# Moving some reciprocal deviations of the layer norms from GpSimd's power to ScalarE's logarithm and exponential

**Profile.** The page is one execution under the profiler, slowest core; times in us unless marked ns, Lnnn a source line. Parts: engine busy times, 40 slices in busy tenths (PEclk is TensorE's granted clock), DMA queues, the critical chain, the costliest instruction groups (busy, mean ns, idle before and its releaser), DMA issues.

```text
span 236.0 us, 4727 instructions; the slowest of 8 cores (235.6 to 236.0 us)
## 1 busy us (share of the span) xinstructions
PE 219.7 (93%) x1714; PEld 170.0 (72%) x1714; DVE 189.1 (80%) x452; ACT 163.1 (69%) x298; POOL 24.6 (10%) x55
## 2 busy tenths in 40 slices
PE   6888999999999899899997999999999999989992
PEld 6643433445464498699994799988888888779991
DVE  2698999998989988899998999750695734799866
ACT  2248988899956376689966689956404323789993
POOL 2510013000001023000031000220000000000053
PEclk9999999999999999999999999999999999999999
DMA  6998366023500000000000000000000000000003
GB/s 129 257 336 258 115 185 174 1 88 92 181 0 3 1 3 0 0 3 0 3 3 0 0 3 0 3 3 0 3 0 0 1 3 0 0 0 3 1 3 89
DMA packets 4759, 11.46 MB, mean 49 GB/s; under 512 B 384, under 2 KB 2432, under 8 KB 4608
## 3 DMA queue, kind: packets, MB, share of 16 engines
q1 hardware_dynamic: 4736, 11.15, 15.9%
HBM read 10.63 MB, written 0.52 MB: 47 GB/s over the span
## 4 chain that ended last, share of the span: by engine, by line
PE 60%; DVE 16%; ACT 12%; issue 9%; DMA 1%; POOL 1%; DVEq 0%; ACTq 0%; POOLq 0%; SPq 0%
PE psum L960 12%; PE psum L618 6%; PE psum L1296 5%; PE psum L639 4%; ACT att_wt L1381 4%; DVE gat_y L319 4%; PE psum L592 3%; PE psum L791 3%; PE psum L1319 3%; PE psum L1324 3%; PE psum L630 3%; ACT gat_pr L500 2%; DVE gat_t L346 2%; PE psum L986 2%; PE psum L250 2%
## 5 line engine op out<-in xcount | busy, mean ns | idle before, releaser
L1503 DVE SCALAR_TENSOR_TENSOR att_wt<-att_wt,clip_high 128x1024 f32<-128x1024 f32 x32 | 37.7, 1217 | 1.7 <-ACT att_wt L1381 1.5
L1381 ACT ACTIVATE att_wt<-psum,bounds 128x1024 f32<-128x1024 f32 x32 | 33.9, 1114 | 5.3 <-PE psum L1296 5.2
L346 DVE CUSTOM_DVE_ANT_0 gat_t<-gat_y,gat_s2quarter 128x1024 f32<-128x1024 f32 x24 | 29.4, 1226 | 3.5 <-ACT gat_pr L500 0.5
L960 PE MATMUL psum<-fc_H,clip_high 128*128 128x257 f32 x128 | 29.5, 380 | 0.0
L960 PEld LDWEIGHTS psum<-fc_H,clip_high 128*128 128x128 f32 x128 | 23.7, 190 | 3.2 <-issue 0.2
L319 DVE SCALAR_TENSOR_TENSOR gat_y<-gat_s2row,gat_H,nbias 128x1024 f32<-128x1024 f32 (+1 forms) x20 | 21.2, 1059 | 0.9 <-ACT gat_s2row L300 0.9
L500 ACT ACTIVATE gat_pr<-gat_t,gat_minus_max 128x1024 f32<-128x1024 f32 x16 | 18.4, 1148 | 3.2 <-DVE gat_minus_max L346 3.2
L1296 PE MATMUL psum<-att_qT,att_kT 32*128 32x256 f32 (+1 forms) x192 | 18.3, 480 | 0.8 <-ACT att_wt L1381 0.7
L141 POOL TENSOR_TENSOR ln_rstd<-ln_var_eps,minus_half 128x2 f32<-128x2 f32 (+1 forms) x13 | 10.3, 792 | 79.7 <-DVE ln_var_eps L128 79.7
L592 PE MATMUL psum<-ident,gat_pr 128*128 128x128 f32 x128 | 16.8, 274 | 1.3 <-ACT gat_pr L500 1.3
L904 ACT ACTIVATE fc_ev<-psum,fc_rden 128x256 f32<-128x256 f32 x8 | 3.8, 474 | 20.3 <-DVE fc_rden L852 20.3
(11 more groups left out here) (180 smaller groups left out, 423.2 us busy)
## 6 DMA issues: line engine op xcount, KB each, us to landing
adj<-in_adjT SPq DMA_DIRECT2D x8, 512.0 KB, 6.8
adj<-in_adj SPq DMA_DIRECT2D x8, 512.0 KB, 3.8
later<-in_later SPq DMA_DIRECT2D x1, 1418.5 KB, 13.0
x<-in_x SPq DMA_DIRECT2D x2, 256.0 KB, 3.7
out_x<-x SPq DMA_DIRECT2D x4, 128.0 KB, 1.8
first<-in_first SPq DMA_DIRECT2D x1, 257.0 KB, 5.8
```

Of the source, the lines that this page charges most:

```text
L346: dve.tensor_tensor_reduce(self.m["t"][:, t % 2, :], self.m["y"][:, t % 2, :], self.m["s2quarter"][:], -STEEP, HIGHEST, ALU.add, ALU.min, ...
L960: last = pe.matmul(self.acc(t), self.prT[:, j, t * P:(t + 1) * P], self.H[:, j, 2:W2 + 3], start=(j == 0), stop=(j == NT - 1))
L1381: act.activation(self.wt[:, u % WT_RING, 2 * p:2 * p + 2, :], self.scores[:, 2 * p:2 * p + 2, :], ACT.Exp, bias=self.w["minus_clip"][:], s ...
L1503: dve.scalar_tensor_tensor(out=wt, in0=wt, scalar=LOWEST_WEIGHT, in1=high, op0=ALU.max, op1=ALU.min).then_inc(self.wt_made, 1)
```

**Old kernel.**

- time, median of 3 runs: 238.46 us (237.94 to 260.23)
- the profiled execution: time, span: 237.76 us, 236.0 us
- PE busy: 219.7 us, 93%
- DVE busy: 189.1 us, 80%
- ACT busy: 163.1 us, 69%
- POOL busy: 24.6 us, 10%
- L141 on POOL for the four norms: 13 instructions, 10.3 us
- L141 on POOL for `z_norm`: 3 instructions, 696 to 1017 ns each

**Task.**

```python
def _layernorm(x, axis=-1, eps=1e-05):
    m = jnp.mean(x, axis=axis, keepdims=True)
    v = jnp.var(x, axis=axis, keepdims=True)
    return (x - m) / jnp.sqrt(v + eps)
...
    h = jnp.maximum(_layernorm(x), 0.0)        # norm 0
    x = x + attention(h, adj)                  # clipped chunked softmax, 4 heads; a layer norm at its end
    h = jnp.maximum(_layernorm(x), 0.0)        # norm 1
    x = x + gat_elu(h, adj)                    # masked graph attention
    h = jnp.maximum(_layernorm(x), 0.0)        # norm 2
    x = x + gat_plain(h, adj)                  # masked graph attention
    h = jnp.maximum(_layernorm(x), 0.0)        # norm 3
    x = x + dense_then_masked_gat(h, adj)
```

**Change tried.** Reciprocal deviations of chosen tiles are made by ACT as exp(-0.5 ln(variance + epsilon)): both halves of norm 0, the last two tiles of `z_norm`, of norm 1 and of norm 2. For these tiles DVE no longer adds epsilon (it is ACT's bias) and POOL has no power; all others stay. ACT's table set is named by hand at the start.

```diff
+    def scalar_rstd(self, act, eps, k):
+
+        t0, t1 = self.rstd_ranges[k]
+        act.wait_ge(self.mv_made, t1)
+        act.activation(self.log_var[:, t0:t1], self.mv[:, t0:t1, 1], ACT.Ln, bias=eps).then_inc(self.act_rstd_made, 1)
+        act.wait_ge(self.act_rstd_made, 2 * k + 1)
+        act.activation(self.rstd[:, t0:t1], self.log_var[:, t0:t1], ACT.Exp, scale=-0.5).then_inc(self.act_rstd_made, 1)
+
+    def wait_rstd(self, eng, t):
+        for k, (t0, t1) in enumerate(self.rstd_ranges):
+            if t0 <= t < t1:
+                eng.wait_ge(self.act_rstd_made, 2 * k + 2)
+                return
+        eng.wait_ge(self.rstd_made, t + 1)
...
-        self.vector_eps(dve, t0, t1)
+        if (t0, t1) not in self.rstd_ranges:
+            self.vector_eps(dve, t0, t1)
...
     def vector_scale(self, dve, t):
-        dve.wait_ge(self.rstd_made, t + 1)
+        self.wait_rstd(dve, t)
...
         act.wait_ge(self.consts_made, CONSTS)
+        act.preload_act_table_set("natural_log_exp_and_others")
         act.activation(self.first_exp[:], self.w["minus1"][:], ACT.Exp)
+        self.norm.scalar_rstd(act, self.w["eps"], 0)
         for j in self.jobs.pre:
+            if j == ("q", 0, 0):
+                self.norm.scalar_rstd(act, self.w["eps"], 1)
...
         for t in range(HALF_TILES):
             next_norm.scalar_relu_scale(act, t)
+        self.z_norm.scalar_rstd(act, self.w["eps"], 0)
...
-        for t in (0, HALF_TILES):
-            self.norm.gpsimd_rstd(pool, w["minus_half"], t, t + HALF_TILES)
...
-            norm.gpsimd_rstd(pool, w["minus_half"], t0, t1)
+            if (t0, t1) not in norm.rstd_ranges:
+                norm.gpsimd_rstd(pool, w["minus_half"], t0, t1)
...
-        norm0 = Norm(c, "ln0", x, y, x_loaded)
-        norm1 = Norm(c, "ln1", x, y, x1, by_act=NT - LAST)
-        norm2 = Norm(c, "ln2", x, y, x2)
+        norm0 = Norm(c, "ln0", x, y, x_loaded, rstd_by_act=((0, HALF_TILES), (HALF_TILES, NT)))
+        norm1 = Norm(c, "ln1", x, y, x1, by_act=NT - LAST, rstd_by_act=((NT - LAST, NT),))
+        norm2 = Norm(c, "ln2", x, y, x2, rstd_by_act=((NT - LAST, NT),))
...
                         nxt.scalar_hT(act, 1)
                         nxt.scalar_H(act, 0)
+                        nxt.norm.scalar_rstd(act, w["eps"], 0)
                         nxt.scalar_s2(act, 1)
...
                 gat1.scalar_s2(act, p)
+            norm1.scalar_rstd(act, w["eps"], 0)
             for t in range(HALF_TILES, NT - LAST):
                 norm1.scalar_relu_scale(act, t)
```

More of the change, by code:

```diff
@@ L40 @@
 WT_RING = 3
-CONSTS = 7
+CONSTS = 8
 HT_BO_AT = 7
@@ L98, with __init__ @@
 class Norm:
-    def __init__(self, c, tag, x, y, x_ready, ctx=None, by_act=0):
+    def __init__(self, c, tag, x, y, x_ready, ctx=None, by_act=0, rstd_by_act=()):
         self.x, self.y, self.x_ready = x, y, x_ready
+        self.rstd_ranges = rstd_by_act
+        if rstd_by_act:
+            self.log_var = c.sb(f"{tag}_log_var", [P, NT], F32, ctx)
+            self.act_rstd_made = c.sem(f"{tag}_act_rstd_made")
         self.stats = c.sb(f"{tag}_stats", [P, NT, 6], F32, ctx)
@@ L108, in __init__ @@
         self.mv_made = c.sem(f"{tag}_mv_made")
-        self.eps_added = c.sem(f"{tag}_eps_added")
-        self.rstd_made = c.sem(f"{tag}_rstd_made")
+        if sum(t1 - t0 for t0, t1 in rstd_by_act) < NT:
+            self.eps_added = c.sem(f"{tag}_eps_added")
+            self.rstd_made = c.sem(f"{tag}_rstd_made")
         self.y_made = c.sem(f"{tag}_y_made")
@@ L150, in vector_minus_mr @@
     def vector_minus_mr(self, dve, t0, t1):
-        dve.wait_ge(self.rstd_made, t1)
+        self.wait_rstd(dve, t1 - 1)
         dve.scalar_tensor_tensor(out=self.minus_mr[:, t0:t1], in0=self.mv[:, t0:t1, 0], scalar=-1.0,
@@ L173, in __init__ @@
     def __init__(self, c, tag, att, x, x_ready, ctx):
-        super().__init__(c, tag, x, None, x_ready, ctx)
+        super().__init__(c, tag, x, None, x_ready, ctx, rstd_by_act=((NT - LAST, NT),))
         self.att = att
@@ L465, in vector_late @@
                     norm.vector_mean(dve, t)
-                norm.vector_eps(dve, first, second + 1)
+                if (first, second + 1) not in norm.rstd_ranges:
+                    norm.vector_eps(dve, first, second + 1)
             if p < PAIRS - 1 or not last_stats_first:
@@ L1602, in vector_x @@
     def vector_x(self, dve, t):
-        dve.wait_ge(self.z_norm.rstd_made, t + 1)
+        self.z_norm.wait_rstd(dve, t)
         dve.wait_ge(self.xb_made, 2)
@@ L1696, in gpsimd @@
         pool.memset(w["minus_clip"][:], -CLIP).then_inc(self.consts_made, 1)
+        pool.memset(w["eps"][:], LN_EPS).then_inc(self.consts_made, 1)
         pool.wait_ge(self.consts_made, CONSTS)
@@ L1743, in program @@
         nbias = c.sb("nbias", [P, NT, N], BF16)
-        bounds = c.sb("bounds", [P, 3])
+        bounds = c.sb("bounds", [P, 4])
         w = {"later": later, "ident_t": ident, "ident": ident[:], "s2_wide": c.sb("s2_wide", [P, GATS, P]),
              "minus1": c.sb("minus1", [P, 1]), "far": bounds[:, 0:1],
-             "minus_clip": bounds[:, 1:2], "lowest": bounds[:, 2:3],
+             "minus_clip": bounds[:, 1:2], "lowest": bounds[:, 2:3], "eps": bounds[:, 3:4],
              "minus_half": c.sb("minus_half", [P, NT])}
@@ L1843, in _ @@
             for t in range(0, NT, 2):
-                norm2.gpsimd_rstd(pool, w["minus_half"], t, t + 2)
+                if (t, t + 2) not in norm2.rstd_ranges:
+                    norm2.gpsimd_rstd(pool, w["minus_half"], t, t + 2)
             for t in range(0, NT, 2):
```

**Effect.** The kernel needs nearly the same time, 0.2% less.

The changed kernel takes 237.84 us (median of 20 runs) against 238.31 us for the kernel before (20 runs): ratio 0.998, 95% interval 0.9972 to 0.9988, so about 0.5 us less. In the last two experiments the chip granted a lower clock from the first border on, with times near 260 us for both kernels; there only runs beside each other, or cores with the same clock, are compared.

The account below looks back on a forecast made before the run. PE was taken as busy almost throughout, with ACT setting attention's pace; head -0.4, first border +0.3, second border -0.4 gave -0.5 us, from 238.1 to 237.6 us, range 236.4 to 238.6 us.

Parts of the forecast that it names:

- the last two tiles of norm 2: Between the two masked stages: POOL's 0.70 us is on the chain of waits, ACT has room; tiles come 0.4 us sooner.
- The head: Norm 0 at kernel start: 0.2 us saved at the first turn plus 0.2 us in the second half, 0.4 us saved.
- only about 0.2 us comes through, since the last transposes are queued until about 7.7: Norm 0's first half: scaling begins about 1.0 us earlier, but PE's 32 filling transposes let only about 0.2 us through.
- The second scaling: Norm 0's second half: DVE idled 1.20 us for POOL, holding up keys and second turn; 0.2 us more saved.
- The first border: Behind attention: ACT is the busier side, its evacuations start later though the last scaling's deviation comes sooner; 0.3 us lost.
- The bad case: Strongest way to the other side: attention swallows the head's gain and the first border's delay grows; 238.8 us.
- its two steps: Head gain swallowed by attention, where ACT sets the pace; delay of ACT's evacuations behind attention grows to 1 us.
- the second border: Between the two masked stages: ACT replaces POOL's 0.70 us power for norm 2's last two tiles; 0.4 us saved.

Follow-up runs that it names:

- the last two experiments: Changed kernel with the first border back on GpSimd: 259.83 us against 260.62 us; changed kernel with five tiny VectorE additions: 259.91 us against 260.62 us.

**Why the prediction was right in its sum and not in its terms.**

The forecast was 237.6 us, 0.5 us less, and 0.5 us less was measured. The direction and the size of the whole hold, but three terms missed and cancelled each other.

- **Main cause, forecast as 0.4 us: the last two tiles of norm 2.** It was said that GpSimd's 0.70 us power is on the chain of waits between the two masked stages and that ScalarE has room. So it is: from the first gat_t (a masked stage's first tensor of scores) of one stage to that of the next the time fell from 32.05 to 31.50 us, and with this part alone on ScalarE the kernel took 237.63 us against 238.28 us (ratio 0.998, interval 0.997 to 0.9989), the gain of the whole change. It was under-sized by 0.15 us. From the end of the mean and variance (125.09) to the end of the deviation 0.56 us pass now; before, they were 1.12 us (124.81 to 125.93).
- **The head, forecast as 0.4 us.** The faster route is there: 0.60 us from the mean and variance to the first scaling instead of 1.54 us, where 1.0 us had been forecast as saved. What failed is the overlap behind it, the step "only about 0.2 us comes through, since the last transposes are queued until about 7.7". It took the end of PE's filling transposes from one core of one execution. That end differs from core to core, as PE runs them at the slower pace for a longer or shorter time: the last one ended at 7.3 to 8.4 us before, and at 7.2 to 8.7 us in the changed kernel. Before, VectorE's scaling released the first turn on five cores, the slowest among them (fillers done at 7.85, turn at 7.96, first scores at 12.96). In the changed kernel the fillers hold it on all eight cores, and the slowest core is the one where they end last (turn at 8.54, first scores at 13.13). The slowest core sets the time, so cores with early fillers gain and the time shows little of it.
  The second scaling did come sooner, and made the way from turn to scores 4.59 instead of 5.00 us, but not on the cores where it already was 4.59, those with late fillers. How much of that is ScalarE's is not shown: before, GpSimd cleared a buffer while VectorE scaled, and two of the scalings took 0.94 and 0.75 us instead of 0.34; with norm 0 gone from GpSimd's stream it clears at 1.98 us. No run moves the clearing alone.
  With norm 0 alone on ScalarE the ratio was 0.9999 (0.9983 to 1.0015), which leaves anything from 0.4 us gained to 0.4 us lost. The span averaged over all eight cores fell from 235.96 to 235.56 us, while that of each run's slowest core stayed on average (236.34 and 236.35 us), one run of 11 with a core at a granted clock of 0.991 included. With 24 fillers instead of 32 under the changed kernel the time was 236.89 us (ratio 0.9943), 0.9 us below what the changed kernel's ratio gives, which is what the fillers had held back.
- **The first border, forecast as 0.3 us lost.** The mechanism, ScalarE's evacuations starting later, is there (the relu scaling begins 0.1 us later against the statistics), but the stretch from norm 1's first statistics to the first gat_t is only about 0.05 us longer: 12.50 us, against 12.46 us with this border put back on GpSimd. What was missed: the two turns behind it need both the relu scaling and VectorE's scaling, and VectorE's ended 0.5 us sooner against the statistics (8.93 us behind their start, before 9.43), so that PE did both turns at once and ScalarE's two evacuations ran back to back, in 0.66 us.
- **Not forecast: 0.26 us lost 40 us behind the last changed instruction.** The change takes five instructions out of VectorE's stream, and a pause of about 0.3 us, which no stretch of the kernel before shows, now falls ahead of the first factor of the fully connected stage (VectorE began 0.32 us behind ScalarE's last factor instead of 0.04). With five tiny instructions put back the pause moved to the reduction at the start of that chain; with two or three of the five taken out (the head alone, or the head and norm 2, on ScalarE; 450 and 449 instructions of VectorE, where the kernel before has 452 and the changed one 447) the way through the first masked stage was 0.17 us longer instead, and with one taken out (norm 2 alone, 451) no stretch was. The pause stands ahead of the 444th of VectorE's records (waits counted) both in the changed kernel and with five put back, on all cores, and ahead of the 316th in the two kernels with 0.17 us, on all cores with the usual clock. That it is the fetch of the next instruction block is argued, not shown: behind the end of each of these pauses, by 0.6 to 1.1 us, an 8 KB transfer starts on an instruction queue, but the trace doesn't say for which engine, and with norm 2 alone such a transfer starts beside the same factor without a pause. (The Trainium skill, "Runtime: NRT & Kernel Launch", section "Instruction fetch mechanics", says that an engine's instructions are refilled in blocks by a DMA queue of its own, and calls the cost of a block's border mostly hidden. The traces show two queues that carry instructions and nothing else; if this pause is such a border, 0.3 us of it weren't hidden.)
- **The bad case.** A head gain of nothing, 1.0 us lost at the first border and 0.4 us gained at the second were put at 238.8 us; from 238.1 us they come to 238.7 us, and either lies above the top of the range, 238.6 us. Neither of its two steps happened in that size: the first border cost 0.05 us.

The ledger behind the first scores is then: 0.05 lost, 0.55 gained, 0.26 lost, which is 0.24 us gained on every core. The ratio says 0.48 us (0.29 to 0.67). The rest of about 0.2 us is what the head brought the slowest core, by subtraction; no run measures it, and where the fillers happened to end moves it from run to run. So the sum was right partly by luck: the second border was put 0.15 us too low and the loss at the first 0.25 us too high, and that made up for about 0.2 us too much at the head and for the 0.26 us that had not been forecast.

**What to carry to other kernels.**

A tiny norm quantity is best made by the engine that has room just then: two ScalarE instructions of 0.3 and 0.2 us beat VectorE's addition and GpSimd's power by 0.56 us where the result was waited for and ScalarE had room; at the border where ScalarE was busy the exchange brought nothing (0.05 us lost). Before forecasting a gain at the head, look at all cores and at the slowest, and at what else moves in the stream that got shorter: work that only keeps PE busy sits in the same queue, and when its inputs come sooner it must be shortened with them; where they don't come sooner, shortening it costs more than it saves. Sum the change over stretches between fixed instructions, for terms of a few tenths cancel in the total.

**What the runs showed of the hardware.**

- PE's pace on the fillers isn't the same on all cores: the same 32 transposes, begun at 2.0 us, ended anywhere from 7.2 to 8.7 us, as the distance from one to the next falls from 0.21 to 0.11 us at 5.1 to 8.2 us in one execution of the changed kernel. The trace's records of the granted clock begin within 0.1 us of that moment, at 1.00 (2.4 GHz). What sets the moment stays open.
- Idle times of PE of 0.95 and 1.48 us at the head were followed on two cores by a granted clock of 0.50 (1.2 GHz) and products that took 3.34 and 3.54 instead of 1.96 us, while two other cores stood idle for 1.3 us and kept their pace; the kernel before lost 1.3 us by losing eight fillers (239.57 against 238.28 us), while the changed kernel gained 0.9 us by the same edit.
- A pause of about 0.3 us goes with a place in VectorE's stream of instructions. Taking out one to five tiny instructions far ahead let it show in another stage, where it cost 0.26 us (five out), 0.17 us (two or three out) or nothing (one out); what such an instruction does made no difference that these runs show.
- While GpSimd cleared 1024 columns for 0.95 us, VectorE's scalings of 128 columns took 0.94 and 0.75 us, and 0.34 us without it, on all cores. That the clearing is the cause is not tested.
